# Five weight loads of a decoder layer moved from SyncE's DMA queue to ScalarE's, and the first weight's halves put ahead of the first row's normalisation on VectorE

### What is the reference?

```python
def unit_projection(x):
    f = jnp.fft.fft(x)
    return jnp.fft.ifft(f / (jnp.abs(f) + EPS)).real

def attn(x, Wq, bq, Wk, bk, Wv, bv):
    query = unit_projection(jnp.einsum('bsd,ed->bse', x, Wq) + bq)
    keys = unit_projection(jnp.einsum('bsd,ed->bse', x, Wk) + bk)
    values = unit_projection(jnp.einsum('bsd,ed->bse', x, Wv) + bv)
    return unbind(jnp.cumsum(bind(keys, values), axis=1), query)

x = x + attn(layernorm(x), ...)                  # Fourier attention
x = x + xattn(layernorm(x), ctx, ...)            # Kp = ctx @ Wk + bk; Vp = Kp @ Wv + bv; softmax
x = x + ffn(layernorm(x), ...)                   # sigmoid(xr @ W_r) * (relu(xk @ W_k)**2 @ W_v)
```

### What was edited?

The loads of the three weights, the transform matrix and the constants are asked for from ACT's queue, ahead of its table load; SP keeps the first x, the first context, the k weight and all others, in their old order. The transform matrix gets a semaphore of its own, which the first fold waits for, and DVE's sums wait for the weight alone. On DVE the sums and parts of weight 0 stand ahead of the first row of h.

```diff
--- before.py
+++ after.py
@@ -218,6 +218,7 @@
         consts_in, squares_in, rows_in = sem("consts_in"), sem("squares_in"), sem("rows_in")
         aw_in = [sem(f"aw_in{i}") for i in range(3)]
         raw_in = [sem(f"raw_in{i}") for i in range(4)]
+        dft_in = sem("dft_in")
         wo_in, ffn_in = sem("wo_in"), sem("ffn_in")
         x_in = [sem(f"x_in{b}") for b in range(B)]
         k_in, q_in = ([sem(f"{name}_in{r}") for r in range(R)] for name in "kq")
@@ -457,15 +458,6 @@
             def load(dst, src, done):
                 sp.dma_start(dst, src.rearrange("(c p) n -> p c n", p=P)).then_inc(done, 16)
 
-            def load_dft():
-                sp.dma_start(dft_sb, dft[0:P]).then_inc(aw_in[0], 16)
-
-            def load_aw(i):
-                load(aw[:, i], attn_w[i], aw_in[i])
-
-            def load_consts():
-                sp.dma_start(cols[:], columns).then_inc(consts_in, 16)
-
             def load_squares():
                 sp.dma_start(squares_sb[:], squares).then_inc(squares_in, 16)
 
@@ -550,13 +542,8 @@
                 sp.dma_start(out[b, s * P:(s + 1) * P], x_sb[:, b, s]).then_inc(y_out, 16)
 
             load_x(0)
-            load_aw(0)
-            load_dft()
-            load_consts()
             load_c(0)
-            load_aw(1)
             load_raw(0)
-            load_aw(2)
             load_squares()
             load_x(1)
             load_x(2)
@@ -668,7 +655,7 @@
 
                 to = bank(BANK["fold"][i])
                 take((BANK["fold"][i],), wf_done, i + 1)
-                need(pe, aw_in[0], 32 if i == 0 else 0)
+                need(pe, dft_in, 16 if i == 0 else 0)
                 pe.wait_ge(aw_done, i + 1)
                 for c in range(DC):
                     for t in range(2):
@@ -1054,6 +1041,15 @@
 
         @block.scalar
         def _(act):
+            def load_dft():
+                act.dma_start(dft_sb, dft[0:P]).then_inc(dft_in, 16)
+
+            def load_aw(i):
+                act.dma_start(aw[:, i], attn_w[i].rearrange("(c p) n -> p c n", p=P)).then_inc(aw_in[i], 16)
+
+            def load_consts():
+                act.dma_start(cols[:], columns).then_inc(consts_in, 16)
+
             def exp_tables():
                 nc.scalar.preload_act_table_set("natural_log_exp_and_others")
 
@@ -1251,6 +1247,11 @@
                 act.wait_ge(rf_mm, b + 1)
                 act.activation(flat(tanh[:]), bank(BANK["ffn_r"][b]), ACT.Tanh, scale=0.5).then_inc(tanh_done, 1)
 
+            load_aw(0)
+            load_dft()
+            load_consts()
+            load_aw(1)
+            load_aw(2)
             exp_tables()
             fold_out(0)
             k_high(0)
@@ -1396,7 +1397,7 @@
                 v.memset(flat(max_parts[:]), 0.0).then_inc(patterns_set, 1)
 
             def row_sums_of(i):
-                v.wait_ge(aw_in[i], 32 if i == 0 else 16)
+                v.wait_ge(aw_in[i], 16)
                 v.tensor_reduce(row_sums[:, i], aw[:, i], AX.X, ALU.add).then_inc(left_done, 1)
                 if i == 0:
                     v.wait_ge(consts_in, 16)
@@ -1648,9 +1649,9 @@
 
             x_stats(0)
             x_moments(0)
-            h_norm(v, 0)
             row_sums_of(0)
             parts_of(0)
+            h_norm(v, 0)
             row_sums_of(1)
             parts_of(1)
             row_sums_of(2)
```

### Where does the old version spend its time?

One profiled execution on the slowest core, in us unless ns is written; L12 is line 12 of the kernel. 1 busy time (PEld: TensorE's weight loads), 2 busy tenths in 40 slices (PEclk: granted clock), 3 DMA queues, 4 the chain that ended last, 5 costly groups with the idle time before them and its releaser, 6 DMA issues.

```text
span 166.7 us, 3201 instructions; the slowest of 8 cores (164.5 to 166.7 us)
## 1 busy us (share of the span) xinstructions
PE 145.3 (87%) x1036; PEld 107.0 (64%) x1036; DVE 132.1 (79%) x325; ACT 113.7 (68%) x179; POOL 65.1 (39%) x131
## 2 busy tenths in 40 slices
PE   0079999999999999699999999899988876988992
PEld 0078585757975888376667565765675555867881
DVE  0667566998899989995989996998899869895564
ACT  3014678996977893727795898999899867354520
POOL 3201502056003799895250022595064432358200
PEclk9999999999999999969999999999999999999999
DMA  4898999300606623300602460000000000000113
GB/s 119 210 233 299 403 290 286 133 0 0 191 0 187 190 70 107 83 12 23 170 12 74 141 180 16 0 4 2 12 0 6 0 0 0 4 0 0 63 63 126
DMA packets 14659, 15.46 MB, mean 93 GB/s; under 512 B 1518, under 2 KB 13102, under 8 KB 14638
## 3 DMA queue, kind: packets, MB, share of 16 engines
q1 hardware_dynamic: 14644, 15.27, 31.5%
HBM read 6.10 MB, written 1.05 MB: 43 GB/s over the span
## 4 chain that ended last, share of the span: by engine, by line
PE 73%; DVE 9%; ACT 7%; issue 5%; DMA 2%; POOL 1%; ACTq 0%; DVEq 0%; POOLq 0%
PE banks L655 18%; PE banks L647 10%; PE banks L695 8%; PE banks L812 7%; PE banks L619 5%; PE banks L773 5%; PE banks L859 4%; PE banks L795 4%; DVE neg_max L1495 3%; PE banks L638 3%; PE banks L675 2%; PE banks L710 2%; DMA x_sb<-in_x 2%; ACT L1221 1%; ACT probs L1191 1%
## 5 line engine op out<-in xcount | busy, mean ns | idle before, releaser
L1495 DVE TENSOR_REDUCE neg_max<-banks 128x4 f32<-128x1024 f32 x32 | 37.7, 1217 | 5.2 <-PE banks L773 5.1
L1191 ACT ACTIVATE probs<-banks 128x1024 f32<-128x1024 f32 x20 | 19.9, 1044 | 1.4 <-PE banks L795 1.4
L1865 POOL TENSOR_TENSOR var_eps<-moments,eps_sb 128x2 f32<-128x2 f32 x8 | 1.9, 235 | 33.3 <-DVE moments L1434 33.3
L695 PE MATMUL banks<-wf,hT 128*128 128x512 f32 x32 | 14.6, 595 | 0.0
L773 PE MATMUL banks<-k_stack,q_stack 64*128 64x256 f32 x128 | 13.0, 307 | 1.8 <-issue 1.6
L795 PE MATMUL banks<-q_stack,k_stack 64*128 64x256 f32 x128 | 13.6, 312 | 1.2 <-ACT spectral L1191 0.6
L795 PEld LDWEIGHTS banks<-q_stack,k_stack 64*128 64x128 f32 x128 | 9.1, 185 | 6.6 <-issue 2.6
L675 PE MATMUL banks<-spectral 128*128 128x128 f32 x24 | 4.2, 329 | 9.3 <-DVE spectral L1414 9.3
L773 PEld LDWEIGHTS banks<-k_stack,q_stack 64*128 64x128 f32 x128 | 9.4, 191 | 4.6 <-issue 3.9
L1191 ACT ACTIVATE spectral<-banks 128x1024 f32<-128x1024 f32 x12 | 11.7, 1034 | 0.2 <-PE banks L795 0.2
L812 PE MATMUL banks<-probs,v_sb 128*32 128x256 f32 x160 | 10.3, 383 | 0.6 <-ACT probs L1191 0.6
(11 more groups left out here) (189 smaller groups left out, 391.5 us busy)
## 6 DMA issues: line engine op xcount, KB each, us to landing
k_stack<-k_parts SPq DMA_DIRECT2D x24, 128.0 KB, 2.4
q_stack<-q_parts SPq DMA_DIRECT2D x24, 128.0 KB, 2.3
x_sb<-in_x SPq DMA_DIRECT2D x4, 256.0 KB, 8.4
cT<-in_ctx SPq DMA_DIRECT2D x4, 256.0 KB, 6.9
spectral<-in_attn_w SPq DMA_DIRECT2D x3, 256.0 KB, 6.0
k_stack<-g_cross SPq DMA_DIRECT2D x3, 256.0 KB, 6.3
q_stack<-sums SPq DMA_DIRECT2D x3, 256.0 KB, 6.4
out_rows<-x_sb SPq DMA_DIRECT2D x3, 256.0 KB, 2.1
```

The costliest lines, as they stand in the source:

```text
L695: last = pe.matmul(to, hT[:, c, s * P:(s + 1) * P], wf[:, c, 0:2].rearrange("p i n -> p (i n)"), start=(c == 0), stop=(c == DC - 1), skip_ ...
L1191: act.activation(probs_of(b, j).rearrange("p h s n -> p (h s n)"), pairs[T_PAIR[b][j]][:], ACT.Exp, scale=SOFTMAX_SCALE).then_inc(exp_done, 1)
L1495: v.tensor_reduce(neg_max[:, b % R, :, 2 * j:2 * j + 2].rearrange("p s c -> p c s"), pairs[N_PAIR[b][j]][:].rearrange("p (c s n) -> p c s ...
```

### How fast was the old version?

| | before |
|---|---|
| median of 3 runs | 169.32 us (168.19 to 169.73) |
| profiled execution: its own time | 168.76 us |
| profiled execution: span of the slowest core | 166.7 us |
| spans of the 8 cores | 164.5 to 166.7 us |
| PE busy | 145.3 us (87%) |
| DVE busy | 132.1 us (79%) |
| ACT busy | 113.7 us (68%) |
| POOL busy | 65.1 us (39%) |
| share of the chain that ended last | PE 73%, DVE 9%, ACT 7%, issue 5%, DMA 2% |

### Did it help?

Slower: a run takes 1.3% more time than it did.

| | before | after |
|---|---|---|
| median | 169.31 us (168.19 to 169.73) | 171.09 us (169.93 to 171.35) |
| ratio, 95% interval | | 1.0126, 1.0081 to 1.0171 |
| spans of the 8 cores | 164.5 to 166.7 us | 166.5 to 167.9 us |
| median of the 8 spans | 166.05 us | 167.45 us |

The account below looks back on a forecast made before the run. TensorE, nearly always busy from the first fold on, was taken to bound the kernel through the start of the first spectra. Of 0.7 us gained at the last fold most arrives: 169.3 less 0.6 gives 168.7 us, range 167.0 to 170.2.

Parts of the forecast that it names:

- The step that failed: Head, first fold: starts at about 7.4 to 8.3 us instead of 9.30, if weight and row have both landed.
- Row sums at 5.1: DVE in the head: row sums of the first weight taken at about 5.1 us instead of 6.92.
- The k weight: Load for the k projection: lands between 10 and 10.7 us, so the projection starts 0.4 to 1.1 us ahead of 11.14.
- The last weight: Load for the last fold: landing unchanged at 12.53, fold starts at 14.8 instead of 15.53, 0.7 us gained.
- Little bandwidth from a second queue: Loads in the head: DMA engines are nearly full, so a second queue adds little bandwidth.
- The slower rival: TensorE gap between first fold and projection: slow matmuls return, about 2 us lost, 170.8 us; slower by over 1% had 0.13.
- That the head arrives at the end: Start of the first spectra sets the rest; most of the 0.7 us gain arrives, later ACT and DVE waits swallowing part.

### Why was the prediction wrong?

The prediction was 168.7 us, 0.6 less than before, from a first fold that starts 1.0 to 1.9 us earlier. The kernel took 171.09 us.

**The main cause.** The constants, 9 KB with the bias that every weight's correction needs, land at 9.6 us instead of 6.4 (medians of the cores), now that they are asked for third on ACT's queue, behind a weight and the transform matrix, while SP's queue feeds the same DMA engines beside it. DVE has its row sums and waits for them, by 2.61 us on the slowest core; the bias is taken at 9.7 instead of 7.3, and the first fold starts at 11.3 instead of 8.9: 2.3 us, all from this wait. With the constants' load alone put back on SP behind x, the kernel ran at 0.997 (0.9929 to 1.0012) of the time before, with a first fold at 8.4; the prediction's 168.7 us stand for 0.996, though the interval holds 1 as well. With the constants alone moved to a late place in the kernel before, it ran at 1.0174 (1.0075 to 1.0273). Both ways it is this one small load.

**The step that failed.** The prediction let the first fold start at 7.4 to 8.3 "if weight and row have both landed". It named the wait for the weight and for x and left out the constants, which the diff moves as well and which DVE needs 0.7 us behind the start of its row sums. Before, they landed at 6.4, with the bias taken at 7.3, so they had 0.9 us to spare, and moving them used up 3.2. Even at their old place they would have held the forecast back: row sums at 5.1 want the bias at 5.8 or so, and the constants landed at 6.5 on that core. A load that isn't waited for in the trace of before is not free of charge in that of after: its margin had to be in the sum.

**Row sums at 5.1.** The prediction had them start at 5.1 us. They started at 6.2 (before 6.5). x, no longer alone at the front, landed 1.6 us later (5.2 for 3.6), where the prediction allowed 1. In every kernel with loads on both queues x landed at 4.4 to 5.2, in every one with all loads on SP at 3.6 to 4.0. And there was less to be had than the 1.17 us of idle DVE and 0.73 us of h suggest: with the new order alone on DVE, every load on SP, and weight and matrix still under one semaphore, the row sums started at 6.4, as they then waited 2.09 us on one core for the transform matrix. DVE's idle time before h overlapped with a wait for loads that lay right behind it; the order alone gave 0.2 us in the first fold and a ratio of 0.9971 (0.9916 to 1.0026).

**The k weight.** Forecast to land between 10 and 10.7 us; it landed at 9.8 (median), a little ahead of that. It had no effect, since the fold ahead of the k projection ended later.

**The last weight.** Forecast to land as before. On the slowest core its sums started at 15.23 instead of 12.53, after 1.03 us of waiting for it. As medians, the weight landed at 13.4 instead of 11.1, so this step missed as well. It isn't a second cause of the loss: in the changed kernel TensorE works on without a wait from the first fold to the spectra on all eight cores, so nothing that landed late behind the first fold held it. And with SP's later loads held back the weight landed at 11.2, while the ratio was still 1.0112 (1.0031 to 1.0192).

**Little bandwidth from a second queue.** The prediction called the DMA engines nearly full. Right. From 4 to 8 us they were busy for 0.87 of the time before and 0.94 after, on the slowest core of each. Columns: stretch, us, busy time of PE, PEld, DVE, ACT, POOL, clock, DMA share, GB/s; before, then after:

```profile
4.00:8.00 4.00, 0.00 (x0) 0.00 (x0) 2.58 (x10) 0.00 (x0) 0.90 (x2) 1.00 0.87 207
```

```profile
4.00:8.00 4.00, 0.00 (x0) 0.00 (x0) 1.67 (x6) 0.74 (x1) 0.90 (x2) 1.00 0.94 262
```

These two cores alone would say 262 GB/s for 207. But over the first 10 us, as medians of the cores, the changed kernel moved 198.5 GB/s, and the two kernels with all loads on SP's queue 180 (the kernel before) and 200 (the same with the constants asked for late), so no gain stands out from the spread.

What the second queue changes is who comes first: while x and the weight are in flight, nothing has its place to itself. The Trainium skill states this outright ("DMA: Bandwidth & Descriptors", section "Issuing engines are not separate DMA queues"): transfers from either engine run on the same 16 DMA engines and interleave, so that a second issuer saves only the time of asking. The trace agrees: x landed 1.6 us later, and the constants, though asked for 0.45 us sooner, 3.2 us later.

**The slower rival.** The prediction's way to a slower time, a gap of TensorE between first fold and k projection, did not happen: on all eight cores the projection followed at once (on the slowest, 11.61 with 2.04, then 13.45). The time it gave, 170.8 us, was near, for another reason.

**That the head arrives at the end.** The prediction let the start of the spectra set the rest. Right in kind: the spectra started 1.6 us later in the median core (18.1 for 16.5) and the kernel took 1.8 us longer. (As means over the cores the first fold is 2.2 us later and the spectra 1.8.) With the slowest cores alone it doesn't add up so well: their spectra are 2.56 us apart (19.19 and 16.63), their spans 1.2. Part of that may be a stretch in the middle of the kernel before, on three of its cores, where the granted clock fell. Core 7 of the kernel before, then the same stretch on the slowest core after:

```profile
70.00:74.00 4.00, 3.78 (x27) 2.89 (x26) 3.67 (x4) 1.27 (x3) 3.82 (x7) 0.72 0.02 6
```

```profile
70.00:74.00 4.00, 3.17 (x21) 1.83 (x20) 4.00 (x5) 3.77 (x8) 3.22 (x10) 1.00 0.28 79
```

Ahead of the fall, from 66 to 70, PE had been busy for 2.69 of the 4 us on core 7, and for 2.94 and 2.51 on the other two. That alone does not tell them apart: cores 4 and 6 had 2.40 and 2.75 there and kept a clock of 1.00. How much of the difference the fall makes up was not tried.

**What made the constants late.** They landed 2.2 us behind the matrix, which had been asked for 0.55 us before them on the same queue (9.6 and 7.4, as medians). The traces suggest why: the loads land roughly in the order in which they were asked for, over both queues together. Between matrix and constants SP asked for the k weight, and that landed at 9.8. Moving five loads to ACT brought SP's requests for the context and the k weight forward, from 2.71 and 3.66 to 1.25 and 1.74, and so ahead of the constants. Counted over both queues, the loads asked for ahead of the constants were 640 KB before and 1152 KB after; with the constants late on the one queue they were 1408 KB, and the constants landed at 10.1. Asked for first on ACT's queue, with nothing ahead, they took 2.9 us, and holding back only loads asked for behind them brought them forward by no more than half a microsecond.

This is a reading of the landings and stays open: what stands ahead of the constants on ACT's queue and the context and k weight on SP's beside it were not tried apart.

### What carries over to other kernels?

Before a load changes its queue or its place, list every consumer's wait and the margin of each load in it, the smallest ones too: here 9 KB with 0.9 us to spare, moved together with 900 KB, cost 1.8 us. List the loads that stay as well, for taking others out of their queue brings them forward. A second queue on DMA engines that are busy for nine tenths of the time gave no bandwidth that could be told here, it made the first loads share; so what the critical path needs first should stand first. Asked for right behind x, the small load that everything waits for was in time again. And idle time of an engine is a gain only if the data for what is put there has landed: here an order that seemed worth up to 1.9 us gave 0.2 by itself, and 0.5 with the weight's own semaphore and the constants in time.

### What did the runs show of the hardware that was not expected?

In the changed kernel with the constants' load put back on SP, the cores of one execution differ widely in how fast TensorE gets behind its first fold. Core 1, then core 0, then core 4, PE's rows from the first fold:

```profile
7.83 2.05 PE L666 MATMUL banks<-spectral 128*128 128x128 f32 x8 [7.83 <-DVE spectral L1415]
9.71 2.54 PE L638 MATMUL banks<-cT,wk_sb 128*128 128x256 f32 x8
12.09 1.09 PE L666 MATMUL banks<-spectral 128*128 128x128 f32 x8
...
14.55 3.67 PE L686 MATMUL banks<-wf,hT 128*128 128x512 f32 x8
```

```profile
9.01 2.05 PE L666 MATMUL banks<-spectral 128*128 128x128 f32 x8 [9.01 <-DVE spectral L1415]
12.17 3.78 PE L638 MATMUL banks<-cT,wk_sb 128*128 128x256 f32 x8 [1.12 <-DMA wk_sb<-in_wk]
15.75 1.91 PE L666 MATMUL banks<-spectral 128*128 128x128 f32 x8
```

```profile
7.47 2.05 PE L666 MATMUL banks<-spectral 128*128 128x128 f32 x8 [7.47 <-DVE spectral L1415]
10.80 3.40 PE L638 MATMUL banks<-cT,wk_sb 128*128 128x256 f32 x8 [1.28 <-DMA wk_sb<-in_wk]
14.04 1.10 PE L666 MATMUL banks<-spectral 128*128 128x128 f32 x8
```

Core 1 goes from the first fold straight on, and its second fold takes 1.09 us; it reaches the spectra at 14.55, 2 us ahead of the median before. Core 0 stands for 1.12 us until the k weight lands, its projection takes 3.78 us and its second fold still 1.91, nearly twice as long; it reaches the spectra at 19.44. This is the slow case that the prediction feared, on another kernel. But core 4 stands even longer, for 1.28 us, and its second fold takes 1.10 us. So a gap behind the first fold does not by itself bring the slow matmuls back, and why core 0 stayed slow and core 4 did not is open.

The granted clock of the profile reads 1.00 in these stretches on all three cores, so the factor has to be read from the durations of equal matmuls, not from that column. The first fold is slow on every core of every kernel here (2.04 to 2.05 us), behind an engine that had done nothing yet. The Trainium skill ("TensorE: Matmul & The Clock Gate", section "What's actually happening") has two rates for the array, 1.2 and 2.4 GHz, with the lower one for an array that comes from idling. The trace agrees for the first fold: 2.05 us against 1.09 for the second is near that factor.
